# Re-staging the attention loop of a fused post-norm layer: key sums, features and rope moved to earlier tiles

## The edit

The steps are staged anew. In step t TensorE sums the keys of t+1 and projects q and k of t+3; VectorE normalises q of t+1, finishes the features of t+2, applies rope to t+3 (the sine as one operation in place of two), masks all scores of t-1 in one operation in place of two, and clamps the reciprocal of the denominator within the last multiply. The loop body holds eight tiles, so that a sequence starts at a fixed place in it; at a start the state and the key sums are cleared by two memsets of their own, and the products with the empty state are left out. v reaches the other half of the partitions by two DMAs, and ScalarE spreads it in two operations in place of four. The state is kept as blocks of 32 rows by 32 columns per pair of heads, without the columns that were always zero, and multiplied with 32 rows at a time. ScalarE copies y out of PSUM, GpSimd adds the residual, and VectorE only takes its statistics. The ring of x tiles has 8 places, stored where the second weight comes later.

```diff
-XRING = 4
-UNROLL = 4
+XRING = 8
+UNROLL = TILES_PER_SEQ
+KRING = 4
...
-        v_pairs = sb("v_pairs", [P, 2, 2, HEADS // 2, 2 * HD])
+        feat = sb("feat", [P, 1 + KRING, DIM])
+        feat_q = feat[:, 0, :]
+        def feat_k(slot):
+            return feat[:, 1 + slot, :]
...
+        v_pairs = sb("v_pairs", [P, 2, HEADS // 2, 2 * HD])
         den = sb("den", [P, HEADS])
...
         oT = sb("oT", [P, KT, P])
+        y_sb = sb("y_sb", [P, DIM])
...
-        def tile_loop(engine, step):
-            for t in range(UNROLL):
-                step(t, t % UNROLL, t // 2 + 1, None)
+        def tile_loop(engine, step, first=-3, last=TILES + 1):
+            for t in range(first, UNROLL):
+                step(t, t % UNROLL, None)
             with engine.Fori(1, TILES // UNROLL - 1) as i:
                 for u in range(UNROLL):
-                    step(UNROLL * i + u, u, (UNROLL // 2) * i + u // 2 + 1, i)
-            for t in range(TILES - UNROLL, TILES + 1):
-                step(t, t % UNROLL, t // 2 + 1, None)
+                    step(UNROLL * i + u, u, i)
+            for t in range(TILES - UNROLL, last + 1):
+                step(t, t % UNROLL, None)
+        def has(t, shift):
+            return 0 <= t + shift < TILES if isinstance(t, int) else True
+        def loads_of(t, u, i, shift):
+            return (t + shift) // 2 + 1 if i is None else UNROLL // 2 * i + (u + shift) // 2 + 1
...
+            def swap_v(n, p):
+                sp.wait_ge(v_used, n + 1)
+                for half in range(2):
+                    to, rows = (slice(h * HALF, (h + 1) * HALF) for h in (1 - half, half))
+                    sp.dma_start(v_parts[to, p, 1, :], v_parts[rows, p, 2 * half, :]).then_inc(v_swapped, 16)
+            def step(t, u, i):
+                if has(t, 0):
+                    swap_v(t, u % 2)
+                if has(t, 6):
+                    next_tile(t + 6, u % 2)
             next_tile(2, 0)
             next_tile(3, 1)
...
-            def step(t, u, number, i):
-                parity = u % 2
-                if before(t, TILES - 1):
-                    rope_sum(t + 1)
-                if at(t, 2):
+            def add_y(n, p, loads):
+                pool.wait_ge(s_res[p], 16 * loads)
+                pool.wait_ge(y_used, n + 1)
+                row = flat(stream[:, bass.ds(n, 1), :])
+                nc.gpsimd.tensor_tensor(row, y_sb[:], row, ALU.add).then_inc(y_added, 1)
+            def step(t, u, i):
+                if has(t, -2):
                     split_o(t - 2)
-                if before(t, TILES - 3):
-                    split_x(t + 3, (u + 3) % XRING)
-                if before(t, TILES - 1):
-                    split_k(t + 1, 1 - parity)
-                if before(t, TILES):
-                    sum_q(t, parity)
+                if has(t, 4):
+                    split_x(t + 4, (u + 4) % XRING)
+                if has(t, 0):
+                    sum_q(t, u % 2)
+                if has(t, 2):
+                    split_k(t + 2, (u + 2) % KRING)
+                if has(t, 3):
+                    rope_sum(t + 3)
+                if has(t, -2):
+                    add_y(t - 2, u % 2, loads_of(t, u, i, -2))
             nc.gpsimd.memset(v_pairs[:], 0.0).then_inc(zeroed, 1)
...
             def move_v(n, p):
...
                 act.wait_ge(v_ready, n + 1)
                 for half in range(2):
                     rows = slice(half * HALF, (half + 1) * HALF)
-                    last = copy(v_half[rows, p, half, :], b_v[rows], ACT.Copy)
+                    last = copy(v_parts[rows, p, 2 * half, :], b_v[rows], ACT.Copy)
                 last.then_inc(v_used, 1)
             def spread_v(n, p):
-                act.wait_ge(v_used, n + 1)
+                act.wait_ge(v_swapped, 32 * (n + 1))
+                if at(n, 1):
+                    act.wait_ge(o_ready, n)
                 for odd in range(2):
-                    for half in range(2):
-                        to = v_pairs[odd * HALF:(odd + 1) * HALF, p, half, :, odd * HD:(odd + 1) * HD]
-                        src = v_half[half * HALF:(half + 1) * HALF, p, half, :].rearrange("k (a b c) -> k a b c", b=2, c=HD)
-                        last = copy(to, src[:, :, odd, :], ACT.Copy)
+                    rows = slice(odd * HALF, (odd + 1) * HALF)
+                    src = v_parts[rows, p, odd:odd + 2, :].rearrange("k h (a b c) -> k h a b c", b=2, c=HD)[:, :, :, odd, :]
+                    last = copy(v_pairs[rows, :, :, odd * HD:(odd + 1) * HD], src, ACT.Copy)
                 last.then_inc(v_spread, 1)
...
+            def move_y(n):
+                act.wait_ge(y_ready, n + 1)
+                if at(n, 1):
+                    act.wait_ge(y_added, n)
+                copy(y_sb[:], b_y[:, 0:DIM], ACT.Copy).then_inc(y_used, 1)
+            def move_q(n):
+                act.wait_ge(qT_psum, n + 1)
+                q = b_qT.rearrange("p (k n) -> p k n", k=KT)
+                if at(n, 1):
+                    act.wait_ge(qT_summed, n)
+                copy(qT_heads[:, :, 0, :], q, ACT.Copy, scale=const("even")).then_inc(qT_ready, 1)
+                copy(qT_heads[:, :, 1, :], q, ACT.Copy, scale=const("odd")).then_inc(qT_ready, 1)
+            def move_k(n):
+                act.wait_ge(kT_psum, n + 1)
+                copy(kT[:], b_kT.rearrange("p (k n) -> p k n", k=KT), ACT.Copy).then_inc(kT_ready, 1)
+            def step(t, u, i):
+                if has(t, 2):
+                    features(t + 2)
+                if has(t, 4):
+                    split_x(t + 4, (u + 4) % XRING, loads_of(t, u, i, 4))
+                if has(t, -1):
+                    spread_v(t - 1, (u - 1) % 2)
+                if has(t, 0):
+                    move_q(t)
+                    move_v(t, u % 2)
+                    move_k(t)
+                if has(t, 2):
+                    split_k(t + 2, (u + 2) % KRING)
+                if has(t, -2):
+                    move_y(t - 2)
+                if has(t, -1):
+                    move_o(t - 1)
             split_x(0, 0, 1)
             for k in range(KT):
                 act.wait_ge(s_wqkv[k], 16)
                 copy(wqkv_hl[:, 0, k, :], raw_qkv[:, k * 3 * DIM:(k + 1) * 3 * DIM], ACT.Copy).then_inc(w_high, 1)
-            split_x(1, 1, 1)
             act.wait_ge(s_wout, 16)
             copy(wout_hl[:, 0].rearrange("p k n -> p (k n)"), raw_out, ACT.Copy).then_inc(w_high, 1)
...
-            def rope(n):
+            def rope_part(n, u, sine):
+                position = u % TILES_PER_SEQ
+                table = rope_tab[:, position:position + 1, sine * HD:(sine + 1) * HD].broadcast_to([P, 2 * HEADS, HD])\
+                    .rearrange("p h (a c) -> p h a c", a=2)
+                qk = b_qk.rearrange("p (h a c) -> p h a c", a=2, c=HD // 2)
+                to = (rope_sin if sine else rope_cos).rearrange("p (h a c) -> p h a c", a=2, c=HD // 2)
+                return nc.vector.tensor_tensor(to, qk[:, :, ::-1, :] if sine else qk, table, ALU.mult)
+            def rope_cosine(n, u):
                 dve.wait_ge(qk_ready, n + 1)
                 if at(n, 1):
                     dve.wait_ge(roped_ready, n)
-                qk = b_qk.rearrange("p (h c) -> p h c", c=HD)
-                position = n % TILES_PER_SEQ
-                cos = rope_tab[:, bass.ds(position, 1), 0:HD].broadcast_to([P, 2 * HEADS, HD])
-                nc.vector.tensor_tensor(rope_cos.rearrange("p (h c) -> p h c", c=HD), qk, cos, ALU.mult)
-                half = HD // 2
-                for a, b in ((0, half), (half, 0)):
-                    sin = rope_tab[:, bass.ds(position, 1), HD + a:HD + a + half].broadcast_to([P, 2 * HEADS, half])
-                    last = nc.vector.tensor_tensor(rope_sin.rearrange("p (h c) -> p h c", c=HD)[:, :, a:a + half],
-                                                   qk[:, :, b:b + half], sin, ALU.mult)
-                last.then_inc(qk_used, 1)
...
+            def rope_sine(n, u):
+                rope_part(n, u, 1).then_inc(qk_used, 1)
...
             def mask_state(p, which):
-                pairs = b_state.rearrange("p (k n) -> p k n", k=KT).unsqueeze(2).broadcast_to([P, KT, 4, PAIR])
-                mask = const("head_mask").rearrange("p (r n) -> p r n", r=4).unsqueeze(1).broadcast_to([P, KT, 4, PAIR])
                 return nc.vector.tensor_tensor(
-                    state_sb[:, p, which].rearrange("p k (r n) -> p k r n", r=4), pairs, mask, ALU.mult)
-            def carry(t, u, i):
-                if i is None and t % TILES_PER_SEQ == 0:
-                    if t > 0:
-                        dve.wait_ge(state_ready, 2 * t)
-                    nc.vector.memset(b_acc, 0.0)
-                    nc.vector.drain()
-                elif i is not None and u == 0:
-                    with dve.If_eq(dve.to_reg(i % (TILES_PER_SEQ // UNROLL)), 0):
-                        dve.wait_ge(state_ready, 2 * t)
-                        nc.vector.memset(b_acc, 0.0)
```

(221 more changed lines are left out.)

72 lines of the change are left out of this document (15 added, 57 removed).

## The program it belongs to

```python
# x: (8, 1024, 256); 16 heads of 16; all f32
qkv = x @ w_qkv;  q, k, v = split(qkv);  q, k = apply_rope(q), apply_rope(k)
q = elu(q * SCALE) + 1;  k = elu(k * SCALE) + 1        # features
def step(carry, qkv_t):                                # causal scan over the 1024 tokens
    kv = kv + einsum('bhd,bhm->bhdm', kt, vt);  ks = ks + kt
    denom = maximum(einsum('bhd,bhd->bh', qt, ks), 1e-06)
    return (kv, ks), einsum('bhd,bhdm->bhm', qt, kv) / denom[..., None]
x = layernorm(x + out @ w_out)                         # out: the scan's outputs
W1, W2 = (sum over the top 32 of 64 of softmax weight * A[i] @ B[i])   # 256x1024, 1024x256
x = layernorm(x + gelu(x @ W1) @ W2)
```

## The kernel as it stood

| what | value |
|---|---|
| time, median of 3 runs | 982.92 us (979.42 to 983.47) |
| the profiled execution: time, span | 982.45 us, 980.2 us |
| TensorE matmul busy | 893.9 us (91%) |
| VectorE busy | 735.9 us (75%) |
| ScalarE busy | 568.3 us (58%) |
| GpSimd busy | 292.7 us (30%) |

### One profiled run, no edit

The page is one execution under the profiler, slowest core; times in us unless marked ns, Lnnn a source line. Parts: engine busy times, 40 slices in busy tenths (PEclk is TensorE's granted clock), DMA queues, the critical chain, the costliest instruction groups (busy, mean ns, idle before and its releaser), DMA issues.

```text
span 980.2 us, 36967 instructions
## 1 busy us (share of the span) xinstructions
PE 893.9 (91%) x14408; PEld 758.8 (77%) x14408; DVE 735.9 (75%) x1824; ACT 568.3 (58%) x1358; POOL 292.7 (30%) x344
## 2 busy tenths in 40 slices
PE   3889889888889888889789999999999999999996
PEld 2777777777777777777667898888888888888885
DVE  5888889989888988889766756666666666666664
ACT  3776777777777777777645556333333333444441
POOL 3464556556556555556450000000000000000000
PEclk9999999999999999999999999999999999999999
DMA  6311111111111111110039991111111111111101
GB/s 174 89 40 33 32 43 32 32 43 32 32 43 32 32 43 32 32 43 21 3 86 231 219 228 33 43 43 43 43 48 59 43 43 43 43 43 43 43 22 43
DMA packets 35335, 56.50 MB, mean 58 GB/s; under 512 B 3684, under 2 KB 28900, under 8 KB 35300
## 3 DMA queue, kind: packets, MB, share of 16 engines
q1 hardware_dynamic: 35300, 56.02, 20.0%
HBM read 39.22 MB, written 8.39 MB: 49 GB/s over the span
## 4 chain that ended last, share of the span: by engine, by line
issue 55%; DVE 26%; PE 14%; DVEq 3%; DMA 1%; POOL 0%; SPq 0%; POOLq 0%; ACT 0%
DVE scores_sb L656 7%; PE psum L818 5%; DVE scratch L581 4%; PE psum L867 4%; DVE q_norm L687 3%; DVE state_sb L596 2%; PE psum L860 2%; DVE stream L643 2%; DVE den L680 2%; PE psum L873 2%; DVE q_norm L678 1%; DVE den_inv L685 1%; DVE den_max L683 1%; DVE scratch L577 1%; DVEq L577 1%
## 5 line engine op out<-in xcount | busy, mean ns | idle before, releaser
L530 ACT ACTIVATE split_store<-psum 128x512 fp32r<-128x512 f32 x128 | 76.8, 600 | 206.2 <-PE psum L818 206.0
L818 PE MATMUL psum<-wqkv_hl,split_store 128*128 128x512 f32 (+1 forms) x768 | 171.0, 359 | 19.4 <-DVE wqkv_hl L563 9.5
L1060 PE MATMUL psum<-w_hl,split_store 128*128 128x512 f32 x512 | 182.8, 401 | 0.0
L818 PE MATMUL psum<-wqkv_hl,w_hl 128*128 128x512 f32 x768 | 181.7, 395 | 0.0
L818 PEld LDWEIGHTS psum<-wqkv_hl,w_hl 128*128 128x128 f32 x768 | 143.2, 188 | 34.1
L818 PEld LDWEIGHTS psum<-wqkv_hl,split_store 128*128 128x128 f32 x768 | 120.1, 193 | 39.0 <-issue 16.6
L373 POOL TENSOR_TENSOR rstd<-var,exponent 128x4 f32<-128x4 f32 x16 | 16.1, 1008 | 444.9 <-DVE var L635 444.9
L1062 PE MATMUL psum<-w_hl,split_store 128*128 128x256 f32 x512 | 143.8, 281 | 0.0
L786 DVE TENSOR_TENSOR split_store<-scratch,split_store 128x512 fp32r<-128x512 f32 x128 | 88.6, 693 | 60.7 <-ACT scratch L534 60.6
L1060 PEld LDWEIGHTS psum<-w_hl,split_store 128*128 128x128 f32 x512 | 96.2, 188 | 23.3
L997 PE MATMUL psum<-split_store 128*128 128x256 f32 (+1 forms) x576 | 93.6, 324 | 4.3 <-DVE split_store L722 2.6
(11 more groups left out here) (99 smaller groups left out, 1652.7 us busy)
## 6 DMA issues: line engine op xcount, KB each, us to landing
slot<-factors SPq DMA_DIRECT2D x64, 320.0 KB, 4.7
xT_in<-xT SPq DMA_DIRECT2D x64, 128.0 KB, 2.0
stream<-x SPq DMA_DIRECT2D x64, 128.0 KB, 2.1
scratch<-stream SPq DMA_DIRECT2D x16, 512.0 KB, 2.9
out<-stream SPq DMA_DIRECT2D x16, 512.0 KB, 2.9
slot<-w_qkv SPq DMA_DIRECT2D x2, 384.0 KB, 4.1
slot<-w_out SPq DMA_DIRECT2D x1, 256.0 KB, 4.8
const_sb<-consts SPq DMA_DIRECT2D x1, 161.0 KB, 4.7
```

The source lines that it names most:

```text
L530: copy(hT_hl[:, 0, f, :], bank[f % RING], ACT.Gelu_apprx_tanh)
L818: product = mm(to, left[a], right[b], start=start and first and i == 0, stop=(last and i == 2) or not start, skip_group_check=not start)
L1060: mm(to.rearrange("p (a n) -> p a n", a=2), high, w2_hl[:, :, f, :], start=(f == 0), stop=True, skip_group_check=True)
```

## Measured

The edit saved 0.65% of the run time.

The change took the kernel from 983.3 to 976.2 us (medians of 19 runs each); the ratio is 0.9935, with a 95% interval of 0.9919 to 0.995. That is faster, clear of the interval but by less than 1%: 7 us where 45 were forecast, and outside the range of 915 to 960 us.

A forecast was written before the change was run, and what follows sets the result against it. It took TensorE as the bound in attention: 6.45 us of work plus 0.1 us a tile gives 6.55 us. 64 x (7.25 - 6.55) = 45 us off 983 gives 938 us, range 915 to 960 us.

The forecast's parts named there:

- VectorE sheds about 1.2 us a tile: Attention stage: residual add, clamp, most of two state masks and the merged sine leave VectorE, about 1.2 of 6.5 us.
- 0.1 us for one round trip: Attention tile: state sums, half-way mask, state sums stay inside a tile and add 0.1 us to TensorE's 6.45 us.
- the choice of 7.25: Old time of an attention tile in the sum, 7.25 us, from which the forecast 6.55 us was subtracted.
- its matmuls are nearly unchanged: 6.45 us of work a tile: Attention stage: TensorE, then the bound, keeps nearly the same matmuls, 0.886 x 7.3 = 6.45 us a tile.
- The rival in the prediction: In-order queues lock step: late swap of v holds TensorE 0.3 us or more a tile, about 1000 us; slower, chance 0.06.

## Afterwards

### Why the prediction was wrong

The prediction said: VectorE sheds about 1.2 us a tile and leaves the path, the tile falls from 7.25 to 6.55 us because TensorE becomes the bound with 0.1 us for one round trip, and 64 tiles give 45 us. It took TensorE's work for unchanged. The rows of the kernel before give 7.4 us for the old tile; put in both places of the sum, 0.886 x 7.4 + 0.1 = 6.66 and 64 x (7.4 - 6.66) = 47 us, it changes little, so the choice of 7.25 is not what failed.

- **The main cause of the small gain: TensorE's loop body grew from four tiles to eight, and no longer stays loaded.** At each of the five jumps back TensorE stood idle for 4.4 to 5.1 us with no engine to wait for in the records. Two blocks of its code began to load in that time, and it went on 1.7 to 2.1 us after the second had landed. Afterwards it ran at a granted clock of 0.50 to 0.53 for some 3 us; a step with a jump took 12.1 to 13.4 us, one without 6.65 us. The five together cost 32 us (65.5 - 5 x 6.65). With TensorE's loop alone written out the kernel took 942.7 us in place of 976.2 us: 33.5 us by these medians, 31.0 us between the two profiled spans (971.0 and 940.0 us), with the arithmetic, the order and the other engines untouched. Writing out the other engines' loops in its place left it at 976.8 us. With most score products and products of scores and v left out of the loop, so that its code is shorter, the jumps cost nothing visible, and 7 blocks of code were loaded in 300 us in place of 68.

- **Where the prediction failed.** The step "its matmuls are nearly unchanged: 6.45 us of work a tile" counted instructions by what they execute and not by where they come from. That the loop body doubled was told as part of the change, and never priced: the sum put the loading of code at nothing, and it cost 32 us. The 24 blocks of code in all in the page before, and 4 of them from 60 to 300 us, in the tile loop, showed a loop that was kept. The size of a tile's code is an estimate from the kernel with TensorE's loop written out, which loaded 65 blocks from 140 to 440 us, in 45 tiles: 1.44 blocks of 16 KB a tile, so some 12 for the new body and, if a tile's code was as long before, some 6 for the old.

- The Trainium skill, "Runtime: NRT & Kernel Launch", section "Instruction fetch mechanics", gives TensorE an instruction memory of 128 KiB, refilled in blocks of 16 KiB. It also states that a taken branch whose target is not in the current window of two pages forces a load of the target page before execution can go on. By an estimate from the 128 KiB, a body of about 6 blocks fits in 8 and one of 12 does not. The runs agree with that: between 130 and 400 us the old body and the one with most score products left out load nothing at their jumps, and all five jumps of the long one stop TensorE for over 4 us. A window of two pages, if it is meant for TensorE too, they do not bear out: the old body of some 6 blocks loaded none from 140 to 440 us.

- **The size of the step came out nearly right, for a wrong reason.** 6.65 us was measured and 6.55 forecast, but TensorE was not the bound. With most score products left out the plain step stayed at 6.65 us. What sets it is a ring through ScalarE and GpSimd, 6.69 us once round and without a matmul in it: rope sum, features, rounding of x, v spread, copies of q, v and k, key split, next rope sum. The prediction saw both engines below TensorE in busy time (75 and 57% before) and dropped them; a ring of queued work on two engines is as long as the sum of its links, though neither engine is full (79 and 73% with TensorE's loop written out). With the rounding of x moved out of it, undisturbed steps fell to mostly 6.2 to 6.3 us, and TensorE's waits for ScalarE from 11.7 to 0.2 us in 340 us.

- **The start was taken as untouched, and was not.** With the steps three tiles ahead, four projections of q and k stand before the first score products where three did, and these start at 32.26 us in place of 26.95, 5.3 us later. With TensorE's loop written out the account closes: first to last score products 466.8 us before and 423.0 us then, a gain of 43.9 us, less 5.3 us at the start, plus 1.6 us behind the last, is 40.2 us between the spans of 980.2 and 940.0 us. The jumps took 31.0 us of that back, to a span of 971.0 us.

- **The rival in the prediction did not happen.** It had the swap of v by DMA hold ScalarE and through it TensorE, for about 1000 us. With TensorE's loop written out, the spread of v that waits for the swap follows the rounding of x with no gap in the chain of waits (one ends and the other starts at 256.20 us). TensorE does wait for ScalarE's copies of v, 0.5 us at most and 11.7 us in 340 us, but ScalarE's own waits there are for GpSimd and TensorE, and none is for a transfer.

### What to carry to other kernels

When a change lengthens a loop body, look at the instruction loads of the profile first: a body that stays loaded shows almost none while it loops, and one that does not shows loads at each jump back, an idle time of several us there that no other engine's work explains, and here a low clock behind it. Writing TensorE's loop out was worth 31 to 33 us, and the same unrolling of the other engines nothing. A bound is a ring, not a busy share: follow the chain once round and add its links before naming the engine that will hold the next step.

### What was not expected of the hardware

- TensorE's code can also be late without any jump. With its loop written out and the rounding of x moved out of the ring, so with hardly another wait, it stopped 21 times in 340 us for 21.9 us in all, in the middle of the score products, the densest burst of short matmuls (64 in 0.91 us). With the loop written out alone, and 0.3 us of other waits in most tiles, it stopped only 8 times for 7.1 us. The kernel before with TensorE's body made eight tiles did so in every second tile, 19 times in 340 us, and lost 72 us in all, jumps and low clock included. All 48 of these stops ended 1.2 to 1.6 us after a block of TensorE's code had landed. The Trainium skill, "Runtime: NRT & Kernel Launch", section "Instruction fetch mechanics", calls the cost of crossing a 16 KiB boundary mostly hidden; in these runs it was not.
- A faster neighbour made the kernel slower: with the rounding of x (0.40 us) moved out of the ring, undisturbed steps were some 0.35 us shorter, and the whole 10 us longer, 3.0 us of it from a later start of the first score products (942.7 to 952.7 us; the two were run on different chips, beside medians of the kernel before of 981.3 and 981.2 us). That the idle time of the slower ring is what lets the code get ahead is argued from these counts alone: no run loaded code at another rate, so it stays open.
